# Reordering three engines around the first routing, and moving the second batch's attention pieces one FFN step later

## The diff under test

Four things move; no operation is added or removed.

- TensorE turns `comb` ahead of the first `down` (and ahead of the wait for the modulation vectors), and not behind it.
- ScalarE copies the turned weights out at the head of step 3, ahead of `act_high(2)`, and not behind it.
- VectorE's seven pieces of the second batch's first pooling move from steps 0 to 6 to steps 1 to 7, so that step 0 has none; the two sums of step 0 are parted over steps 1 and 2, the second together with the first inversion.
- The slots of all later groups of the second batch (`ka`, `x`, `n`, `router`, `cT`) move one step later; the last of them, `cT`, now stands in step 25, which is the first step of the second batch.

```diff
--- before.py
+++ after.py
@@ -65,8 +65,8 @@
 HEAD += [(1, n) for n in ("k0", "k1", "q0", "q1", "v0", "v1")] + [(0, n) for n in ("x0", "x1")]
 HEAD += [(1, "qa0"), (0, "n0"), (0, "n1"), (1, "qa1"), (0, "router")]
 
-SLOT = {"ka0": 7, "ka1": 8, "x0": 14, "x1": 15, "n0": 18, "n1": 19, "router": 20, "cT": STEPS - 1}
-MIXED_STEP = 6
+SLOT = {"ka0": 8, "ka1": 9, "x0": 15, "x1": 16, "n0": 19, "n1": 20, "router": 21, "cT": STEPS}
+MIXED_STEP = 7
 GROUPS = HEAD + [(0, "cT")] + [(1, n) for n in SLOT]
 HALF = [slice(0, S // 2), slice(S // 2, S)]
 NTH = {g: n + 1 for n, g in enumerate(GROUPS)}
@@ -526,9 +526,9 @@
             pe.wait_ge(group_out, len(HEAD) - 2)
             for s in range(3):
                 up(s, s, 0)
+            group(0, "cT")
             pe.wait_ge(mod_ready, 1)
             down(0, 0, True, False)
-            group(0, "cT")
             up(3, 3, 0)
             down(1, 1, False, False)
             peel = LAG + 1
@@ -670,10 +670,10 @@
             peel = LAG + 1
             for s in range(STEPS + peel):
 
+                if s == 3:
+                    out_of(0, "cT")
                 if s >= 1:
                     act_high(s - 1, s - 1)
-                if s == 3:
-                    out_of(0, "cT")
                 if s == SLOT["cT"] + 1:
                     out_of(1, "cT")
                 silu(s, s)
@@ -861,12 +861,12 @@
             def pooling_steps(b):
 
                 return {
-                    0: lambda: (sum_weights(b, 0, "qa"), sum_weights(b, 1, "qa")),
-                    1: lambda: invert(0, 0),
-                    2: lambda: (invert(0, 1), weigh(b, 0, 0, qprod)),
-                    3: lambda: (invert(1, 0), pool_up(b, 0, 0)),
-                    4: lambda: (invert(1, 1), mix_keys(b, 0)),
-                    5: lambda: (weigh(b, 1, 0, qprod), pool_up(b, 1, 0), mix_keys(b, 1)),
+                    1: lambda: sum_weights(b, 0, "qa"),
+                    2: lambda: (sum_weights(b, 1, "qa"), invert(0, 0)),
+                    3: lambda: (invert(0, 1), weigh(b, 0, 0, qprod)),
+                    4: lambda: (invert(1, 0), pool_up(b, 0, 0)),
+                    5: lambda: (invert(1, 1), mix_keys(b, 0)),
+                    6: lambda: (weigh(b, 1, 0, qprod), pool_up(b, 1, 0), mix_keys(b, 1)),
                     MIXED_STEP: lambda: (split_keys(b, 0), split_keys(b, 1)),
                     SLOT["ka0"] + 1: lambda: (sum_weights(b, 0, "ka"), invert(0, 0)),
                     SLOT["ka1"] + 1: lambda: (sum_weights(b, 1, "ka"), invert(0, 1)),
```

## The computation

```python
x = hidden                                   # (2, 512, 256), float32; mod = silu(c) @ wmod
h = layernorm(x) * (1 + ca) + sa
x = x + ga * attention(h)                    # additive attention: exp weights, cumulative sums over tokens
h = layernorm(x) * (1 + cb) + sb
scores = softmax(h @ gate_w.T)               # 16 experts
topk_w, topk_ids = top_k(scores, 6)          # normalised, spread into combine (tokens x experts)
out = sum over experts of combine[:, e] * (silu(h @ g_e.T) * (h @ u_e.T)) @ w2_e.T    # 176 rows each
out = out + shared expert (352 rows, no routing weight)
return x + gb * out
```

```python
qw = exp((query @ Wqa.T + bqa) * scale);  qw = qw / cumsum(qw)
mixed_keys = cumsum(qw * query) * keys
kw = exp((mixed_keys @ Wka.T + bka) * scale);  kw = kw / cumsum(kw)
return cumsum(kw * mixed_keys) * values
```

## Baseline

| What | Value |
|---|---|
| time, median of 3 | 313.11 us (312.96 to 313.35) |
| profiled execution: time, span | 314.06 us, 312.2 us |
| TensorE matmul busy | 277.8 us (89%) |
| VectorE busy | 215.4 us (69%) |
| ScalarE busy, GpSimd busy | 143.8 us (46%), 142.2 us (46%) |
| granted TensorE clock, mean | 0.927 |
| mean of one: `act_h` rounding L642, silu L636, weight rounding L570 (ScalarE) | 599 ns, 598 ns, 840 ns |
| matmuls of L385 that waited for `act_l` between 84 and 125 us | 4.2 us in 2 waits |
| VectorE's wait for `cwide` | 3.9 us, once |

### One profiled run, no edit

One profiled execution on the slowest core, in us unless ns is written; L12 is line 12 of the kernel. 1 busy time (PEld: TensorE's weight loads), 2 busy tenths in 40 slices (PEclk: granted clock), 3 DMA queues, 4 the chain that ended last, 5 costly groups with the idle time before them and its releaser, 6 DMA issues.

```text
span 312.2 us, 3707 instructions
## 1 busy us (share of the span) xinstructions
PE 277.8 (89%) x1156; PEld 218.6 (70%) x1156; DVE 215.4 (69%) x350; ACT 143.8 (46%) x221; POOL 142.2 (46%) x98
## 2 busy tenths in 40 slices
PE   3869455984997889999999999999999999999995
PEld 2636343773885667788888788888888888888883
DVE  2998998998479498799957766744544455454444
ACT  4524722342455235883454457544444444444430
POOL 1493387795142255465536334444443444444300
PEclk9967957795798999999999999999999999999999
DMA  7940002001010764345555254237554445453201
GB/s 216 395 182 1 0 0 76 27 0 50 4 50 4 214 167 160 112 140 176 162 168 167 87 171 131 78 117 235 168 169 152 136 141 162 165 168 118 67 2 67
DMA packets 18352, 37.51 MB, mean 120 GB/s; under 512 B 2944, under 2 KB 4736, under 8 KB 18208
## 3 DMA queue, kind: packets, MB, share of 16 engines
q1 hardware_dynamic: 17424, 35.95, 36.6%
q10 hardware_dynamic: 912, 1.38, 1.3%
HBM read 36.20 MB, written 1.11 MB: 120 GB/s over the span
## 4 chain that ended last, share of the span: by engine, by line
PE 61%; DVE 27%; issue 3%; DMA 3%; POOL 2%; ACT 1%; SPq 0%; DVEq 0%; ACTq 0%
PE bank L385 20%; PE bank L390 20%; PE bank L386 19%; DVE xtok L768 3%; DVE run L793 2%; DVE run L842 2%; DVE mxl L733 2%; DVE stats L716 2%; DMA xtok<-in_x 1%; DVE xtok L755 1%; POOL rstd L274 1%; DMA cwide<-crows 1%; DVE run L845 1%; PE bank L471 1%; DVE run L849 1%
## 5 line engine op out<-in xcount | busy, mean ns | idle before, releaser
L279 POOL TENSOR_TENSOR wl<-stage,wh 128x768 fp32r<-128x768 f32 x50 | 95.8, 1917 | 115.4 <-ACT wh L570 115.3
L385 PE MATMUL bank<-hh,wh 128*128 128x512 f32 x200 | 80.3, 402 | 4.3 <-DVE act_l L966 4.2
L386 PE MATMUL bank<-hh,wl 128*128 128x512 f32 x200 | 79.3, 397 | 0.0
L642 ACT ACTIVATE act_h<-bank 128x512 fp32r<-128x512 f32 x50 | 29.9, 599 | 84.7 <-DVE bank L959 84.6
L390 PE MATMUL bank<-hl,wh 128*128 128x512 f32 x200 | 62.9, 396 | 0.0
L954 DVE TENSOR_TENSOR bank<-bank,cwide 128x512 f32<-128x512 f32 x44 | 30.7, 697 | 42.4 <-PE bank L390 38.4
L966 DVE TENSOR_TENSOR act_l<-bank,act_h 128x512 fp32r<-128x512 f32 x50 | 34.2, 684 | 22.8 <-ACT act_h L642 22.6
L385 PEld LDWEIGHTS bank<-hh,wh 128*128 128x128 f32 x200 | 37.8, 189 | 14.4 <-DVE act_l L966 5.8
L390 PEld LDWEIGHTS bank<-hl,wh 128*128 128x128 f32 x200 | 37.6, 188 | 9.1
L386 PEld LDWEIGHTS bank<-hh,wl 128*128 128x128 f32 x200 | 37.7, 189 | 8.4
L636 ACT ACTIVATE sg<-bank 128x512 f32<-128x512 f32 x50 | 29.9, 598 | 26.4 <-PE bank L390 25.6
(11 more groups left out here) (118 smaller groups left out, 327.3 us busy)
## 6 DMA issues: line engine op xcount, KB each, us to landing
stage<-in_tiles SPq DMA_DIRECT2D x50, 384.0 KB, 3.3
cwide<-crows SPq DMA_DIRECT2D x40, 128.0 KB, 3.4
cwide<-crows SPq DMA_DIRECT2D x8, 224.0 KB, 3.4
cwide<-crows SPq DMA_DIRECT2D x8, 192.0 KB, 3.5
qkv<-in_aw SPq DMA_DIRECT2D x5, 256.0 KB, 6.9
cwide<-crows SPq DMA_DIRECT2D x8, 160.0 KB, 3.4
xT<-in_xT SPq DMA_DIRECT2D x1, 1024.0 KB, 11.7
outT<-xT ACTq DMA_DIRECT2D x4, 256.0 KB, 3.2
```

The costliest lines, as they stand in the source:

```text
L279: pool.tensor_tensor(wl[:, r % RING, :], stage[:, r % STAGE, 0:WCOLS], wh[:, r % RING, 0:WCOLS], ALU.subtract).then_inc(wl_ready, 1)
L385: pe.matmul(out, wts_h[k], x_h[k], start=first and k == 0, stop=False)
L386: pe.matmul(out, wts_l[k], x_h[k], start=False, stop=False)
L642: act.activation(act_h[:, r % 3, :], u_ps[r % 2][:], ACT.Copy).then_inc(acth_ready, 1)
```

## A guess before measuring

TensorE was taken to wait for VectorE, and VectorE for the spread weights, until 119.24 us, then TensorE to set the pace. A gain of 3.4 us less 0.2 gave 313.1 - 3.2 = 309.9 us, between 308.6 and 312.3.

## On the chip

Run time went down by 1.0%.

The change makes the kernel faster: the ratio of after to before is 0.9895, 95% interval 0.9869 to 0.9922, that is 3.3 us of 313.1. The lowest times are 309.47 us after and 312.96 us before; the profiled executions have spans of 308.6 and 312.2 us. (Plain medians, 310.25 and 314.26 us over 22 runs each, contain disturbed runs, which the ratio leaves out.)

A forecast was written before the change was run, and what follows sets the result against it.

The forecast's parts named there:

- Where the limit lies: Between 93 and 119 us TensorE waits for VectorE's low parts; from the matmul at 119.24 TensorE sets the pace.
- Why the weights came late: VectorE's 2.33 us of sums after 92.98 hold ScalarE's next rounding until 95.85, so the copy ends at 99.71.
- TensorE's wait for the combine weights: Ahead of the first down, about 0.6 us, hidden because TensorE waits for VectorE later.
- The size of the step forward: Copy ends near 96.2 instead of 99.71; spread weights arrive about 3.5 us earlier, near 102.1.
- ScalarE's four operations: After VectorE's product of step 1 near 93.65: rounding, silu, weight rounding 0.60, 0.60, 0.84 and copy 0.57 us.
- the way through memory: Store and reload of the turned weights after the copy, taken to last as long as before.
- The moved pieces behind the wait: Inversion and product, 2.4 us, follow the first weighted activations; low part of step 6 near 120 against 123.4, gaining 3.4 us.
- My strongest way to a slower kernel: Copy not earlier, 2.4 us of pieces behind the same 105.59, plus 0.6 us: 316.1 us; slower given 0.09.
- a clock dip or a small new wait: An allowance of 0.2 us taken off the forecast gain of 3.4 us.

## Review

### Why the prediction was right

The main cause of the gain: two sums on VectorE (2.33 us) no longer stand ahead of the product that ScalarE waits for, and ScalarE's copy stands ahead of a rounding. So ScalarE copies the turned routing weights out 3.8 us sooner, the spread weights are first used 4.0 us sooner, and everything VectorE and TensorE do up to 119 us hangs on them. All traces; the first three columns are measured from VectorE's last operation on the combine weights:

| Kernel | to the copy | to the first use | to the end | first use to the end |
|---|---|---|---|---|
| before | 6.39 | 12.84 | 219.45 | 206.61 |
| whole change | 2.62 | 8.84 | 215.72 | 206.88 |
| VectorE's pieces and slots alone | 3.72 | 10.36 | 217.3 | 206.94 |
| the two orders alone | 4.80 | 10.79 | 217.3 | 206.55 |
| whole change, copy at the end of step 3 | 5.03 | 11.50 | 219.0 | 207.49 |
| both orders, only the two sums moved | 2.63 | 8.88 | 215.5 | 206.62 |
| whole change, turn put back | 2.62 | 8.53 | 215.5 | 206.93 |
| whole change, copy put back behind the rounding | 3.73 | 9.90 | 217.45 | 207.55 |

The last column shows that the end follows the weights. From their first use on, the kernels that leave VectorE's later pieces in place need 206.6 us, those that move them 206.9, and the two in which TensorE's granted clock fell to 0.50 (1.2 GHz) behind its last wait for VectorE 207.5. All else that parts the times lies ahead of the first use.

**Where the limit lies.** I had TensorE waiting for VectorE up to 119 us and setting the pace behind it. Right: from the last such wait to the end before took 192.96 us and after 188.77, and the difference of 4.19 us is the one FFN step by which that wait stands later. Nothing won ahead of it was given back. In the timed runs the ratio was 0.9895 (0.9869 to 0.9922), so 309.8 us of 313.1, where 309.9 had been forecast. That the two agree to 0.1 us is partly luck: the interval runs from 309.0 to 310.7, the pair of traces has 3.7 us and not 3.3 between the kernels, and two terms of the sum were off by some tenths, as told below.

**Why the weights came late.** I named VectorE's two sums (2.33 us) between the combine weights and its product of step 1, for which ScalarE's rounding, silu, weight rounding and the copy all wait. Right: that rounding now starts at 93.80 instead of 95.85, behind 3.62 us idle instead of 5.81. With the two sums moved and the other six pieces and the slots left alone (both orders as in the change), the weights were used after 8.88 us and the kernel took 0.9880 (0.9830 to 0.9930) of before: the whole gain. The sums moved with ScalarE's order alone, and the sums moved with no order changed, were not run.

**The two orders.** ScalarE's is worth 1.1 us of the copy's start: put back, the weights came 1.06 us later and the kernel took 0.9950 (0.9908 to 0.9993) of before. Without the move of the sums the orders brought the copy 1.59 us forward in the trace (and a shorter reload the weights another 0.46), but the times (0.9997, 0.9938 to 1.0057) don't resolve it. TensorE's earlier turn is worth nothing here: with it put back the turn still ended 0.69 us ahead of the copy, and the ratio was 0.9907 (0.9866 to 0.9947). I had not parted the two orders; I had only said that TensorE's wait for the combine weights is hidden. It was: the turn waited 0.24 us, and TensorE waited again for VectorE further on (1.03 us at 106.32).

**The size of the step forward.** I forecast the copy's end near 96.2 and the weights near 102.1; they were 96.07 and 101.72, in an execution whose combine weights came 0.13 us later than before. So the weights came 0.5 us sooner than the sum had it, and both of its terms were too long. I had added up ScalarE's four operations (0.60 + 0.60 + 0.84 + 0.57 = 2.61 us), but each starts some 0.1 us ahead of the recorded end of the one before, and the four took 2.27 us, from 93.80 to 96.07. And I had left the way through memory as long as before: from the copy's end to the first use it took 5.88 us before and 5.65 after. In the seven traces whose chain goes through it, the reload's transfer alone lay between 3.04 and 3.77 us. The Trainium skill, "DMA: Bandwidth & Descriptors", section "Latency and other measured facts", puts the fixed cost of a DMA at about 2 us and has it grow with the load on HBM. The spread of the reload fits that (the DMA engines moved 137 GB/s during the shortest one and 175 during the longest), though no run here varied the load alone; the store took less as a whole, 1.59 us after and 1.60 before.

**The moved pieces behind the wait.** An inversion and a product (2.44 us) now follow the weights, but VectorE is one FFN step further when its pieces are done. I put the low part of step 6 near 120 against 123.4 for the same point before; it was ready at 119.77. VectorE's own work of one step more is 1.98 us (`act_low` and the two products, from 110.32 to 112.30 in the timeline of after), so the net price is 2.44 + 1.98 - 4.19 = 0.23 us, and 4.00 us of earlier weights less 3.73 us of earlier end is 0.27. The kernel with only the sums moved doesn't pay it: it took 206.62 us from the first use to the end, as before did (206.61), and ended 0.2 us sooner in its trace than the whole change, less than the times resolve.

**What I mis-sized.** My strongest way to a slower kernel charged the full 2.4 us if the copy had not come forward, plus 0.6 us for TensorE, and gave 316.1. That left out the step that VectorE is ahead. With it the price is 0.2 us, so about 313.3, no change to speak of. The run with the copy held back to the end of step 3 points that way: its weights came only 1.34 us sooner than before, all pieces lay behind them as in the change, and it still took 0.9955 (0.9911 to 0.9999) of before. Its end came 0.45 us sooner than before: 1.34 us of earlier weights, less 0.3 us for the pieces and 0.6 us that TensorE lost at the lower clock.

**The clock.** I took off 0.2 us for a clock dip or a small new wait. In the whole change none came: TensorE's longest wait for `act_l` fell from 2.2 to 1.0 us and the granted clock between 99 and 105 us rose from 0.72 to 1.00. The wait is from before; the stretches (PE, PEld, DVE, ACT, POOL busy, granted clock, DMA share, GB/s) are of before and after:

```profile
110.46 0.50 PE L385 MATMUL bank<-hh,wh 128*128 128x512 f32 x1 [2.20 <-DVE act_l L966]
99.00:105.00 6.00, 6.00 (x21) 4.72 (x20) 2.56 (x3) 2.05 (x4) 2.42 (x2) 0.72 0.27 78
99.00:105.00 6.00, 5.96 (x26) 4.43 (x24) 4.89 (x6) 1.75 (x3) 1.26 (x1) 1.00 0.86 242
```

That rise is not the gain. Before, TensorE waited again for VectorE (2.20 us, up to 110.46) after the slow stretch, so the slow matmuls were hidden. And moving VectorE's pieces alone, with the clock at 1.00 in that stretch too, gave only 2.15 of the 3.73 us in the trace. With the late copy the clock dip did cost time (0.6 us), because there TensorE did not wait for VectorE again behind it.

### What to carry to other kernels

When an engine waits for a value that takes a round trip through memory, follow the value back through every queue that it stands in: here 2.3 us of sums on VectorE, not needed yet, delayed a copy on ScalarE and with it the value. Work that stands ahead of such a wait is free only if nobody needs what the engine does behind it; move it into the idle time of the wait. And price work that moves behind a wait together with the work that this puts ahead: 2.4 us of pieces cost under 0.3 us net.

### What the runs showed of the hardware

A sum on VectorE took 2.64 us instead of 1.22 where GpSimd was in the middle of its own operation. Timelines of after, VectorE and GpSimd:

```profile
95.98 2.64 DVE L793 TENSOR_TENSOR_SCAN run<-ew 128x512 f32<-128x512 f32 x1
...
95.69 1.84 POOL L279 TENSOR_TENSOR wl<-stage,wh 128x768 fp32r<-128x768 f32 x1 [3.60 <-ACT wh L570]
```

The GpSimd operation ends at 97.53, and the sum at 98.62, 1.09 us later. The other way round, where a sum on VectorE was running first (109.25 to 110.41), GpSimd's subtraction of the same shape, begun at 109.60, took 2.44 us and not 1.84. In the first case it looks as if the two don't overlap; in the second they overlap by about 0.2 us at most. This is read from the traces, and the spans on GpSimd are rough; no run was made for it. The Trainium skill, "VectorE: DVE Perf Modes", section "Two Vector instructions with no wait between them", says that VectorE's second SBUF read interface is shared with GpSimd, and both inputs of these sums lie in SBUF; the rows above fit that. It cost nothing here, since VectorE still waited 0.91 us for the weights behind it.

TensorE's clock didn't follow the length of its wait alone. It fell to 0.50 (1.2 GHz) behind waits of 3.67 us (the copy at the end of step 3) and 2.08 us (the copy behind the rounding), and stayed at 1.00 behind a wait of 2.53 us with VectorE's pieces moved alone. In the kernel before, the granted clock was 0.53 from 101 to 103 us, behind a wait of 1.99 us that ended at 98.07, and 1.00 behind one of 2.20 us that ended at 110.46.
